# Gate and up weights of a mixture-of-experts tile copied to a fixed buffer and held stationary, 95 tiles

## What was changed

VectorE copies the gate and up matrices of tile i (128 partitions x 512 columns) from their place in `w_all` to one of three fixed buffers (`wst`), with the place read into a register of VectorE. TensorE holds these matrices stationary and streams the tile's 128 transposed rows past them, so gate and up come out with the inner channels on the partitions. The gated product is then already in the form that the down product takes: its transpose and the copy behind it are gone, and the loops have one step less between gate and down. The loops run over `TILES_MAX` = 95 tiles in place of `TILES_ALL` = 96.

```diff
-        w_gu = [w_flat[:, k * 2 * EI:(k + 1) * 2 * EI + far] for k in range(NK)]
+        w_gu = w_flat[:, 0:NK * 2 * EI + far]
...
-        hh = place("e_h", [P, 2, EI], 86848)
-        hT = place("e_hT", [P, 2, P], 87872)
+        hT = place("e_hT", [P, 3, P], 86848)
+        wst = place("e_wst", [P, 3, NK, 2 * EI], 92160)
...
-        TURN = TILES_ALL
+        TURN = TILES_MAX
...
                     if j >= 2:
-                        te.wait_ge(h_ok, j - 1)
-                    for k in range(NK):
-                        m = te.matmul(b_gu[j % 2][:, 0:2 * EI], xT[:, j % 2, k * P:(k + 1) * P],
-                                      w_gu[k][:, bass.ds(off[j], 2 * EI)], start=k == 0, stop=k == NK - 1)
+                        te.wait_ge(hT_ok, j - 1)
+                    te.wait_ge(wst_ok, j + 1)
+                    for half in range(2):
+                        for k in range(NK):
+                            m = te.matmul(b_gu[j % 2][:, half * EI:(half + 1) * EI],
+                                          wst[:, j % 3, k, half * EI:(half + 1) * EI], xT[:, j % 2, k * P:(k + 1) * P],
+                                          start=k == 0, stop=k == NK - 1)
                     m.then_inc(gu_pe, 1)
-                j = i - 2
-                if 0 <= j < TURN:
-                    te.wait_ge(h_ok, j + 1)
-                    if j >= 2:
-                        te.wait_ge(hT_ok, j - 1)
-                    te.transpose(b_h[j % 2][:, 0:P], hh[:, j % 2, :], ident[:]).then_inc(hT_pe, 1)
...
         def vector(dve):
...
-            for i in range(TURN + 2):
+            for i in range(TURN + 1):
+                if i < TURN:
+                    if i == 0:
+                        dve.wait_ge(att.w_ok, 16 * 4)
+                        dve.wait_ge(att.e_row, 1)
+                    at = dve.value_load(e_off[0:1, i:i + 1], min_val=0, max_val=far)
+                    if i >= 3:
+                        dve.wait_ge(gu_pe, i - 2)
+                    dve.tensor_copy(wst[:, i % 3, :, :].rearrange("p k n -> p (k n)"),
+                                    w_gu[:, bass.ds(at, NK * 2 * EI)]).then_inc(wst_ok, 1)
...
                     dve.wait_ge(silu_ok, j + 1)
-                    if j >= 2:
-                        dve.wait_ge(hT_pe, j - 1)
-                    dve.tensor_tensor(hh[:, j % 2, :], sg[:, j % 2, :], b_gu[j % 2][:, EI:2 * EI],
-                                      ALU.mult).then_inc(h_ok, 1)
-                j = i - 2
-                if 0 <= j < TURN:
-                    dve.wait_ge(hT_pe, j + 1)
-                    if j >= 2:
-                        dve.wait_ge(y_pe, j - 1)
-                    dve.tensor_copy(hT[:, j % 2, :], b_h[j % 2][:, 0:P]).then_inc(hT_ok, 1)
+                    if j >= 3:
+                        dve.wait_ge(y_pe, j - 2)
+                    dve.tensor_tensor(hT[:, j % 3, :], sg[:, j % 2, :], b_gu[j % 2][:, EI:2 * EI],
+                                      ALU.mult).then_inc(hT_ok, 1)
                 sums.vector(dve, i)
```

More of the change, by code:

```diff
@@ L2096, in __init__, with tiles_of @@
         x_first = [s(f"e_x_first{i}") for i in range(LOADS)]
-        xT_pe, xT_ok, gu_pe, silu_ok, h_ok, hT_pe, hT_ok, y_pe, y_ok = (
-            s("e_xT_pe"), s("e_xT_ok"), s("e_gu_pe"), s("e_silu"), s("e_h_ok"), s("e_hT_pe"), s("e_hT_ok"), s("e_y_pe"),
-            s("e_y_ok"))
+        xT_pe, xT_ok, gu_pe, silu_ok, hT_ok, y_pe, y_ok, wst_ok = (
+            s("e_xT_pe"), s("e_xT_ok"), s("e_gu_pe"), s("e_silu"), s("e_hT_ok"), s("e_y_pe"), s("e_y_ok"), s("e_wst_ok"))
         goal_t, goal_ok, spare_ok = s("e_goal_t"), s("e_goal_ok"), s("spare_ok")
         stored = [s(f"e_stored{i}") for i in range(OUTS)]
-        b_x, b_gu, b_h, b_y = bank[0:2], bank[2:4], bank[4:6], bank[6:8]
-        TURN = TILES_ALL
+        b_x, b_gu, b_y = bank[0:2], bank[2:4], bank[6:8]
+        TURN = TILES_MAX
+        def tiles_of(i):
+            return -(-(TURN - i) // OUTS)
         def came(eng, i):
@@ L2116, in sync @@
             sp.wait_ge(att.e_row, 1)
-            for g in range(TURN // LOADS):
+            for g in range(TILES_ALL // LOADS):
                 if g == LOADS:
@@ L2137, in sync @@
             for i in range(OUTS):
-                sp.wait_ge(stored[i], 16 * TURN // OUTS)
+                sp.wait_ge(stored[i], 16 * tiles_of(i))
             sums.load(sp, BATCH - 1)
@@ L2195, in tensor @@
                         te.wait_ge(y_ok, j - 1)
-                    te.matmul(b_y[j % 2][:, 0:HID], hT[:, j % 2, :], w_d[:, bass.ds(off[j], HID)],
+                    te.matmul(b_y[j % 2][:, 0:HID], hT[:, j % 3, :], w_d[:, bass.ds(off[j], HID)],
                               start=True, stop=True).then_inc(y_pe, 1)
@@ L2211, in scalar @@
                     if j >= 2:
-                        act.wait_ge(h_ok, j - 1)
+                        act.wait_ge(hT_ok, j - 1)
                     act.activation(sg[:, j % 2, :], b_gu[j % 2][:, 0:EI], ACT.Silu).then_inc(silu_ok, 1)
@@ L2220, in scalar @@
                 sums.scalar(act, i)
-            act.wait_ge(goal_ok, TURN // LOADS)
+            act.wait_ge(goal_ok, TILES_ALL // LOADS)
             for i in range(TURN + 4, LAST_STEP):
@@ L2251, in vector @@
                     dve.wait_ge(silu_ok, j + 1)
-                    if j >= 2:
-                        dve.wait_ge(hT_pe, j - 1)
-                    dve.tensor_tensor(hh[:, j % 2, :], sg[:, j % 2, :], b_gu[j % 2][:, EI:2 * EI],
-                                      ALU.mult).then_inc(h_ok, 1)
-                j = i - 2
-                if 0 <= j < TURN:
-                    dve.wait_ge(hT_pe, j + 1)
-                    if j >= 2:
-                        dve.wait_ge(y_pe, j - 1)
-                    dve.tensor_copy(hT[:, j % 2, :], b_h[j % 2][:, 0:P]).then_inc(hT_ok, 1)
+                    if j >= 3:
+                        dve.wait_ge(y_pe, j - 2)
+                    dve.tensor_tensor(hT[:, j % 3, :], sg[:, j % 2, :], b_gu[j % 2][:, EI:2 * EI],
+                                      ALU.mult).then_inc(hT_ok, 1)
                 sums.vector(dve, i)
-            for i in range(TURN + 2, LAST_STEP):
+            for i in range(TURN + 1, LAST_STEP):
                 sums.vector(dve, i)
```

## The program it belongs to

```python
g = jnp.einsum('th,ehi->tei', xf, weg)      # H = 256 -> I = 128, E = 32
u = jnp.einsum('th,ehi->tei', xf, weu)
hmid = jax.nn.silu(g) * u * cw[:, :, None]  # cw: weights of the 4 chosen experts, 0 for the others
moe_y = jnp.einsum('tei,eih->th', hmid, wed)
```

## The kernel as it stood

| what | us |
|---|---|
| median of 3 runs | 1157.73 (1157.25 to 1159.36) |
| the profiled execution's own time | 1157.58 |
| its span | 1155.8 |
| TensorE matmuls busy (PE) | 1072.5, 93% |
| weight loads busy (PEld) | 824.0, 71% |
| VectorE busy (DVE) | 829.8, 72% |
| ScalarE busy (ACT) | 681.9, 59% |
| GpSimd busy (POOL) | 417.7, 36% |
| first and last start of gate and up matmuls (L2182) | 963.7 and 1127.9 |

### Profiler output for the unedited kernel

The page is one execution under the profiler, slowest core; times in us unless marked ns, Lnnn a source line. Parts: engine busy times, 40 slices in busy tenths (PEclk is TensorE's granted clock), DMA queues, the critical chain, the costliest instruction groups (busy, mean ns, idle before and its releaser), DMA issues.

```text
span 1155.8 us, 21678 instructions
## 1 busy us (share of the span) xinstructions
PE 1072.5 (93%) x7153; PEld 824.0 (71%) x7153; DVE 829.8 (72%) x1987; ACT 681.9 (59%) x1740; POOL 417.7 (36%) x470
## 2 busy tenths in 40 slices
PE   6798999987979999999999999999999886999993
PEld 3556657473758887788878888778888745888772
DVE  4796997978867776787866878768787462344786
ACT  4554556463557775677665766657667623555554
POOL 9511305050252222232553223622227043555552
PEclk9899999998989999999999999999999987999997
DMA  4000000070099000000010000100002924556664
GB/s 140 1 1 1 1 2 1 2 256 2 27 207 209 16 7 1 1 1 1 31 44 1 1 1 20 55 1 1 1 1 70 397 112 147 193 166 223 228 223 155
DMA packets 50507, 85.31 MB, mean 74 GB/s; under 512 B 5344, under 2 KB 41440, under 8 KB 49632
## 3 DMA queue, kind: packets, MB, share of 16 engines
q1 hardware_dynamic: 42720, 62.91, 18.7%
q0 software_dynamic: 7680, 21.01, 5.1%
HBM read 46.07 MB, written 37.83 MB: 73 GB/s over the span
## 4 chain that ended last, share of the span: by engine, by line
PE 81%; DVE 7%; issue 3%; DMA 3%; ACT 3%; POOL 2%; ACTq 0%; POOLq 0%; SPq 0%; DVEq 0%
PE bank L1661 9%; PE bank L1662 8%; PE bank L1663 8%; PE bank L1711 7%; PE bank L2182 7%; PE bank L1736 6%; PE bank L1723 5%; PE bank L417 4%; PE bank L2196 3%; PE bank L441 3%; PE bank L471 3%; PE bank L421 2%; PE bank L445 2%; PE bank L451 2%; PE bank L2172 2%
## 5 line engine op out<-in xcount | busy, mean ns | idle before, releaser
L1851 ACT ACTIVATE pr<-bank,nmax 128x512 f32<-128x512 f32 (+3 forms) x256 | 131.4, 525 | 128.1 <-DVE nmax L1963 127.9
L2055 POOL TENSOR_TENSOR qT<-rc,rs 128x512 f32<-128x512 f32 x64 | 82.3, 1287 | 278.1 <-DVE rs L1926 278.1
L1858 ACT ACTIVATE pr<-pr,rrec 128x512 f32<-128x512 f32 (+3 forms) x256 | 123.0, 551 | 25.5 <-DVE rrec L1969 25.4
L2156 POOL DMA_INDIRECT ys<-yo,goal_u x96 | 93.1, 970 | 83.5 <-ACT yo L2219 50.0
L1963 DVE TENSOR_REDUCE nmax<-bank 128x1 f32<-128x512 f32 (+3 forms) x256 | 108.6, 484 | 11.4 <-PE bank L1713 9.8
L1711 PE MATMUL bank<-kT,qT 128*128 128x384 f32 (+2 forms) x384 | 112.4, 410 | 4.6 <-DVE oT L1980 3.0
L2182 PE MATMUL bank<-w_all,e_xT 128*128 x384 | 104.8, 396 | 1.3 <-ACT e_xT L2207 0.5
L1736 PE MATMUL bank<-pt,v 128*128 128x384 f32 (+2 forms) x384 | 93.6, 379 | 0.0
L1736 PEld LDWEIGHTS bank<-pt,v 128*128 128x128 f32 x384 | 72.7, 189 | 26.5
L1980 DVE TENSOR_TENSOR oT<-bank,oT 128x512 fp32r<-128x512 f32 x64 | 44.2, 690 | 61.4 <-ACT oT L1878 61.2
L1723 PE MATMUL bank<-ident,pr 128*128 128x128 f32 x640 | 82.1, 273 | 5.8 <-ACT pr L1851 3.5
(11 more groups left out here) (389 smaller groups left out, 2850.1 us busy)
## 6 DMA issues: line engine op xcount, KB each, us to landing
xs<-zeros SPq DMA_DIRECT2D x2, 6168.0 KB, 49.8
w_all<-in_we SPq DMA_DIRECT2D x4, 3072.0 KB, 14.2
xin<-xs SPq DMA_DIRECT2D x23, 514.0 KB, 4.1
yg<-ys SPq DMA_DIRECT2D x16, 512.0 KB, 7.9
raw_wq<-in_wq SPq DMA_DIRECT2D x1, 2048.0 KB, 8.6
x<-x1d SPq DMA_DIRECT2D x4, 512.0 KB, 6.9
x1d<-x SPq DMA_DIRECT2D x1, 1536.0 KB, 8.5
ys<-yo,goal_u POOLq DMA_INDIRECT x96, 3.9
```

What stands on the lines that cost most here:

```text
L1851: act.activation(pr[:, n % 2, P_AT[i]:P_AT[i] + (i + 1) * P], score_place(n, i), ACT.Exp, bias=nmax[:, n % 2, i:i + 1], accum_out=rsum[:, ...
L1858: act.activation(a, a, ACT.Copy, scale=rrec[:, n % 2, i:i + 1]).then_inc(p_ok, 1)
L2055: i = pool.tensor_tensor(dst, rc[:, m % 2, :], rs[:, m % 2, :], ALU.add)
L2156: pool.indirect_dma_start(out=ys[:, :], out_offset=bass.IndirectOffsetOnAxis(ap=goal_u[:, i // LOADS % 4, i % LOADS:i % LOADS + 1], axis=0 ...
```

## On the chip

Run time stayed within half a per cent, up by 0.31%.

| what | before | after |
|---|---|---|
| median of 18 runs, us | 1156.67 (1152.49 to 1161.88) | 1160.2 (1155.93 to 1165.22) |
| ratio to the kernel before, 95% interval | 1 | 1.0031 (1.0015 to 1.0046) |
| profiled execution's own time, us | 1157.58 | 1163.39 |
| its span, us | 1155.8 | 1161.6 |

The changed kernel is slower by 0.31%, some 3.6 us. The profiled execution of after is 3 us above its median, so its span is used for where time lies, and the ratio for how much.

The account below looks back on a forecast made before the run. The prediction took TensorE to set the pace in the experts' steady stretch; 6 us from the transpose and 1.65 us from the dropped tile, less 3 us lost in steps with sums, gave 1157.7 - 6 - 1.65 + 3 = 1153 us, range 1143 to 1166.

Parts of the forecast that it names:

- TensorE gains from the new form: Experts' plain tiles: one transpose fewer, eight gate and up records at 0.88 to 0.96 us; tile from 1.65 to likely 1.59 us.
- the 6 us that were forecast for all 95 tiles: Experts' tiles on TensorE: with the transpose gone, 95 x 0.06 = 6 us saved.
- the price of the steps with sums: Experts' steps with two sums of 0.49 us: some twenty lose 0.1 to 0.2 us each, about 3 us in all.
- The load's price: VectorE's register load in each tile, put at 0.2 us as an estimate.
- the other side: Strongest way to end slower: VectorE sets the pace in steps with sums, costing 14 us, about 1169 us; slower 0.27.
- its 2.2 us a step: VectorE's time per tile in steps with sums: 0.29 + 0.68 + 0.2 for the load + 1.0 for the sums.
- its sum: Whole kernel: 1157.7 - 6 - 1.65 + 3 = 1153 us.
- The copy was bounded well: VectorE's added copy of 512 columns per tile: at most the 0.68 us of such a copy out of PSUM.
- In plain steps the additions fit: Plain tiles: VectorE, busy 7.78 of 20 us, has room for the register load and the copy of at most 0.68 us.
- The dropped tile: Experts' loops: one tile fewer saves that tile's 1.65 us.

## Looking back

### Why the prediction was wrong

The main cause of the outcome is the register load that VectorE does for each tile. With it taken out of the changed kernel (every tile then uses one expert's gate and up matrices, the copies staying as large), the kernel took 1150.9 us, a ratio of 0.9944 (0.9922 to 0.9965) to the kernel before, where the whole change has 1160.2 us and 1.0031 (1.0015 to 1.0046). With the load alone added to the kernel before, its ratio was 1.0041 (1.0027 to 1.0056). While the load is under way VectorE starts nothing else: by the trace's records the copy starts 0.73 us (median) after the load does. Of that, 0.25 us are left as a gap where a row sum of 0.48 us is still running when the load goes out, 0.56 us behind the statistics, and 0.76 to 0.79 us between the end of a square-root operation, which the queue waits for, and the copy.

**That TensorE gains from the new form was right, and sized a little low.** The forecast was that eight records of 128 columns would keep pace with their weight loads, and that a plain tile would fall from 1.65 us to between 1.56 and 1.65 us, likely 1.59. It fell to 1.55 us. The timeline of the changed kernel shows the eight (start, length, records in a row):

```profile
1021.17 1.06 PE L2187 MATMUL bank<-e_xT,e_wst 128*128 128x128 f32 x8
```

A single record lasts 0.28 us, so they start (1.06 - 0.28) / 7 = 0.11 us apart, the low end of what was forecast: the weight loads hide. From tile 0 to tile 60 this gave 5.95 us, the 6 us that were forecast for all 95 tiles.

**The step that failed is the price of the steps with sums: about twenty steps, 0.1 to 0.2 us each, 3 us in all.** It was 34 steps with 0.32 us each on average, 10.7 us. The forecast counted only the steps with two row sums and put nothing on those with statistics and with the small chained operations for the square root. Split by the starts of VectorE's gated product, which runs once a step, the 18 steps with two row sums lost 4.8 us (0.27 each), the 12 others 6.1 us (0.51 each), and the last four none. With the load alone added to the kernel before, the first two groups lost 2.0 and 4.6 us. The gaps above say why: a sum that is still running hides most of the load, the last operations of the other steps little or nothing.

The load's price was wrong too. The one figure that the forecast gave it, 0.2 us, no row supported; the stop is 0.73 us. The trace of the kernel before had a sign of it: TensorE's 96 loads from the same list have records of 0.30 us at least.

The forecast named the other side correctly, VectorE setting the pace in steps with sums, for some 14 us, and gave "slower" a chance of 0.27. That its 2.2 us a step came near the 2.1 us of the steps with two sums is in part luck: it took the copy at 0.68 us, which is 0.44, and the load at 0.2, and the two errors work against each other. That 1160.2 us lies inside the range of 1143 to 1166 us does not bear the forecast out either, since its sum had a gain of 4.7 us.

**The copy was bounded well.** It takes 0.44 us, under the 0.68 us that a copy of the same size out of PSUM takes. The Trainium skill, on the page "VectorE: DVE Perf Modes", section "Mode 2×_2P — use both read ports for one tensor", says that a float32 copy can use both read ports in SBUF, and that this is impossible out of PSUM. The trace agrees in direction, with 437 ns against 682; which ports were used no run shows. With the copy cut to 4 columns and the load kept, the steps fell only from 2.07 to 1.95 us (ratio 0.9991, interval 0.9973 to 1.0009), a third of what removing the load gave.

**In plain steps the additions fit, as forecast.** VectorE waits there, and the load costs nothing: tiles 0 to 60 took 95.68 us in the changed kernel and 95.64 us without the load.

**The dropped tile gave almost nothing that the trace shows.** 1.65 us were counted for it. From tile 94 to the end the kernel took 28.85 us before, with one tile more, and 28.43 us after. What runs there is the last sums and the load of the last sequence's rows from DRAM, for which TensorE waits 5.0 us before and 6.8 us after. The drop was not tried alone, so what it is worth is not shown.

**The place of the copy in the queue is a part, not the main cause.** Staged one tile ahead, so that TensorE has the matrices a whole step earlier, the kernel took 1156.76 us (ratio 1.0003, interval 0.9993 to 1.0012), 0.28% less than the changed kernel, and the steps with sums still took 2.00 us.

### What to carry to other kernels

On VectorE here, a register read was a stop of the whole queue that no busy time shows: price it as such, and look in the trace for idle time in front of the instruction that uses the register. The releaser that a profile names there can mislead: here it was TensorE's product of three tiles earlier, long done. Budget an engine step by step, at the steps where it has the most to do, in elapsed time from the first to the last instruction of the step with its chained waits, and not by its mean busy share. When an engine with time to spare is given work that another engine then waits for, the spare time counts only in the stages that have it: here 60 plain steps gained 0.1 us each, and 34 loaded ones lost 0.32 on average.

### What the runs showed of the hardware

In the changed kernel VectorE's 95 register loads from SBUF have records of 0.305 us (median; the shortest 0.298, the longest 0.74). Behind the load come its register operations, with records of 0.19, 0.02 and 0.05 us and short gaps between them, and 0.73 us (median) after the start of the load the copy starts. So the load itself is under half of the stop, and the register operations behind it are most of the rest. How much of the stop shows depends on the instruction ahead: the gap was 0.76 to 0.79 us behind one that is waited for, and 0.25 us in most cases behind a sum of 0.48 us that is not.

The Trainium skill, on the page "DMA: Bandwidth & Descriptors", section "Latency and other measured facts", gives a floor of about 600 ns for `tensor_load`. The trace does not agree: the records of these loads, which bear that name, start at 298 ns, and the measurement decides.

Float32 records with 128 moving columns and a full weight load each ran 0.11 us apart, though each weight load has a record of 0.19 us: such records overlap, and their length is not their price.
